# Routing of two batches chosen together, and the last batch's steps placed anew, in a mixture-of-experts kernel

**Trace summary.** The page is one execution under the profiler, slowest core; times in us unless marked ns, Lnnn a source line. Parts: engine busy times, 40 slices in busy tenths (PEclk is TensorE's granted clock), DMA queues, the critical chain, the costliest instruction groups (busy, mean ns, idle before and its releaser), DMA issues.

```text
span 208.7 us, 4445 instructions
## 1 busy us (share of the span) xinstructions
PE 181.1 (87%) x1256; PEld 163.1 (78%) x1256; DVE 154.1 (74%) x620; ACT 106.9 (51%) x279; POOL 110.8 (53%) x132
## 2 busy tenths in 40 slices
PE   2994999697599999999999999998899559879891
PEld 2883899596479899999999999998787347667681
DVE  0797787987746998778897977777047997789652
ACT  2479743321027467565657777775003556855431
POOL 1468724777507807777987777745301031434650
PEclk9999555555569999999999999999999996789998
DMA  6999200111024424423212232210165100000113
GB/s 159 334 412 354 86 3 13 51 54 60 31 64 104 103 53 94 104 85 109 65 47 71 79 98 83 67 38 28 38 201 169 35 2 0 0 0 3 50 50 100
DMA packets 16462, 18.24 MB, mean 87 GB/s; under 512 B 2443, under 2 KB 13963, under 8 KB 16424
## 3 DMA queue, kind: packets, MB, share of 16 engines
q1 hardware_dynamic: 14168, 13.28, 22.3%
q0 software_dynamic: 2272, 4.69, 6.6%
HBM read 12.23 MB, written 6.73 MB: 91 GB/s over the span
## 4 chain that ended last, share of the span: by engine, by line
PE 60%; DVE 22%; DMA 6%; ACT 5%; issue 3%; POOL 2%; DVEq 0%; SPq 0%
PE bank L770 12%; PE bank L753 7%; PE bank L761 6%; PE bank L755 6%; PE bank L754 6%; DMA yb<-y_rows 4%; PE bank L682 3%; DVE xg L1389 3%; PE bank L664 3%; DVE stats L1105 3%; PE bank L672 2%; PE bank L738 2%; PE bank L583 2%; PE bank L839 2%; PE bank L650 2%
## 5 line engine op out<-in xcount | busy, mean ns | idle before, releaser
L541 POOL DMA_INDIRECT y_rows<-ys,dst_row x39 | 37.7, 967 | 16.0 <-DVE ys L1327 8.0
L520 POOL DMA_INDIRECT slots<-xr,pos x32 | 31.4, 981 | 24.2 <-ACT xr L940 15.3
L481 POOL TENSOR_TENSOR rstd<-ve,power 128x4 f32<-128x4 f32 x16 | 17.4, 1088 | 39.4 <-DVE ve L1114 39.1
L770 PE MATMUL bank<-down_sb,hid_t 128*128 (+1 forms) x234 | 32.6, 275 | 1.3 <-ACT hid_t L990 1.3
L770 PEld LDWEIGHTS bank<-down_sb,hid_t 128*128 128x128 f32 (+1 forms) x234 | 29.2, 191 | 2.5 <-issue 1.8
L753 PE MATMUL bank<-up_hi,rows_hi 128*128 x78 | 28.6, 367 | 0.5 <-issue 0.2
L990 ACT ACTIVATE hid_t<-bank 128x384 f32<-128x384 f32 x39 | 19.2, 493 | 16.4 <-PE bank L761 16.4
L755 PE MATMUL bank<-up_hi,rows_lo 128*128 x78 | 25.2, 323 | 0.0
L754 PE MATMUL bank<-up_sb,rows_hi 128*128 x78 | 25.1, 322 | 0.0
L986 ACT ACTIVATE xk<-bank 128x352 f32<-128x352 f32 x39 | 18.1, 464 | 13.1 <-PE bank L755 11.1
L1327 DVE COPY ys<-bank 128x128 f32<-128x128 f32 x39 | 11.3, 291 | 14.4 <-PE bank L770 13.8
(11 more groups left out here) (183 smaller groups left out, 384.9 us busy)
## 6 DMA issues: line engine op xcount, KB each, us to landing
up_sb<-in_up_t SPq DMA_DIRECT2D x4, 704.0 KB, 8.4
xb<-slots SPq DMA_DIRECT2D x39, 65.0 KB, 1.9
yb<-y_rows SPq DMA_DIRECT2D x3, 512.0 KB, 4.6
xg<-in_x SPq DMA_DIRECT2D x4, 256.0 KB, 5.1
down_sb<-in_down_t SPq DMA_DIRECT2D x1, 1024.0 KB, 12.4
out_rows<-xh SPq DMA_DIRECT2D x4, 256.0 KB, 2.3
y_rows<-ys,dst_row POOLq DMA_INDIRECT x39, 2.4
slots<-in_spare_rows SPq DMA_DIRECT2D x8, 65.0 KB, 2.5
```

Of the source, the lines that this page charges most:

```text
L520: pool.indirect_dma_start(out=slots_dram, out_offset=bass.IndirectOffsetOnAxis(ap=pos[:, n, at:at + 1], axis=0), in_=xr[n][:, t, :], in_of ...
L541: pool.indirect_dma_start(out=y_dram, out_offset=bass.IndirectOffsetOnAxis(ap=dst_row[:, b:b + 1], axis=0), in_=ys[b % RING][:], in_offset ...
L770: last = mm(ht_bank[par][:, HP:HP + D], hid_t[par][0:kk, c * P:(c + 1) * P], down_sb[0:kk, c, bass.ds(e, 1), :].rearrange("p o c -> p (o c)"),
```

**Old kernel.**

- median of 3 runs: 210.73 us (208.94 to 211.39)
- the profiled execution: 210.56 us, span 208.7 us
- PE busy: 181.1 us (87%)
- DVE busy: 154.1 us (74%)
- ACT busy: 106.9 us (51%)
- POOL busy: 110.8 us (53%)
- chain that ended last: PE 60%; DVE 22%; DMA 6%; ACT 5%

**Reference program.**

```python
def _L0_ffn_ref(x, norm_scale, w_router, w_up, w_down):
    skip = x
    xn = rms_norm(x, norm_scale)
    scores = jnp.einsum('bsd,ed->bse', xn, w_router)      # 8 experts
    _, ids = jax.lax.top_k(scores, TOP_K)                  # 2 of them
    probs = jax.nn.softmax(scores, axis=-1)
    c = jnp.take_along_axis(probs, ids, axis=-1)
    h = jnp.einsum('bsd,ehd->bseh', xn, w_up)              # 2 x 352
    val, gate = jnp.split(h, 2, axis=-1)
    h = val * jax.nn.silu(gate)
    y = jnp.einsum('bseh,edh->bsed', h, w_down)
    yk = jnp.take_along_axis(y, ids[..., None], axis=2)
    return jnp.sum(yk * c[..., None], axis=2) + skip

x = x + _L0_xattn_ref(ctx, ctx, _layernorm(x), wi, mask)   # attention to 77 context rows
x = x + _L0_ffn_ref(_layernorm(x), norm_scale, w_router, w_up, w_down)
x = x + _L1_xattn_ref(_layernorm(x), ctx, mask2, W, diagonal)
x = x + _L1_ffn_ref(_layernorm(x), W_r, W_k, W_v, mu_r, mu_k)
```

**Change tried.** Batches 2 and 3 are chosen, ranked and given their slots in one pass of double width (`width`, `chosen`); batch 2 waits for the router scores of batch 3. The statistics of batch 3 go into rounds 2 to 5 of the loop, one piece each, instead of all into round 2. `list_taken(1)` moves from round 3 to 6, the four list steps from rounds 4 to 7 to rounds 7 to 10, the writing of the last list and its products from round 10 to 13, and the shift for the last norm from round 5 to 8, which puts the four ACT norms of batch 3 into rounds 9 to 12. The table `FRONT` has new numbers.

```diff
-LIST_AT = 1, 10
-LAST_STATS, LIST_STEPS, LAST_NORM = 2, 4, 5
+LIST_AT = 1, 13
+LAST_STATS, TAKEN_AT, LAST_NORM, LIST_STEPS = 2, 6, 8, 7
...
-    s=(11.4, 12.9, 19.5, 33.7),
+    s=(8.6, 10.9, 15.7, 30.0),
...
-    res=(22.4, 26.1, 39.1, 46.4),
+    res=(21.4, 30.7, 40.2, 42.2),
...
-    router=(26.2, 32.2, 43.1, 49.6),
+    router=(25.0, 35.6, 44.3, 45.9),
...
-    choose=(28.9, 36.4, 48.0, 52.1),
-    rank=(31.9, 39.2, 51.1, 54.9),
-    pos=(32.5, 40.2, 51.6, 55.5),
-    d0=(33.1, 43.7, 55.3, 65.9),
+    choose=(26.7, 37.4, 48.2),
+    rank=(29.7, 41.2, 51.4),
+    pos=(30.2, 41.7, 51.9),
+    d0=(30.9, 42.5, 54.1, 64.7),
...
-    d7=(42.4, 52.9, 64.5, 75.1),
-    total=(42.6, 51.4, 55.5),
-    count=(43.2, 54.7),
-    list=(43.8, 56.0),
+    d7=(41.1, 51.7, 63.3, 73.9),
+    total=(42.8, 51.7, 52.2),
+    count=(43.4, 52.4),
+    list=(44.0, 53.0),
...
+        def chosen(n):
+
+            return min(n, TOGETHER)
+
+        def width(n):
+            return B * G - n * G if n == TOGETHER else G
...
             def dispatch(n, j):
 
                 if j == 0:
-                    pool.wait_ge(s["pos_done"], n + 1)
+                    pool.wait_ge(s["pos_done"], chosen(n) + 1)
...
+            def last_stats(i):
+
+                n = B - 1
+                if i < 2:
+                    dve.wait_ge(s["x1"], n + 1)
+                    for t in range(2 * i, 2 * i + 2):
+                        last = v.bn_stats(stats[n][:, t, :], x1[n][:, t, :])
+                    st_step(last)
+                elif i == 2:
+                    for t in range(G):
+                        last = v.bn_aggr(mv[n][:, t, :], stats[n][:, t, :])
+                    st_step(last)
+                else:
+                    v.tensor_scalar(ve[n][:, 1], mv[n][:, :, 1], 1.0 + RMS_EPS, LN_EPS * RMS_EPS, ALU.mult, ALU.add)
+                    v.tensor_scalar(ve[n][:, 0], mv[n][:, :, 1], LN_EPS, None, ALU.add).then_inc(s["ve2"], 1)
...
-                dve.wait_ge(s["rt"], n + 1)
...
+                dve.wait_ge(s["rt"], n + w // G)
...
-                if b == LAST_STATS:
-                    a_stats2(B - 1)
-                if b == LAST_STATS + 1:
+                if LAST_STATS <= b < LAST_STATS + 4:
+                    last_stats(b - LAST_STATS)
+                if b == TAKEN_AT:
                     list_taken(1)
```

More of the change, by code:

```diff
@@ L36 @@
 STAGE_BATCH = (1, 2, 3)
+TOGETHER = 2
 def full_blocks(pairs):
@@ L62 @@
 FRONT = dict(
-    stats=(4.6, 6.8, 9.5, 11.0),
-    t_x=(5.8, 8.6, 10.5, 14.3),
+    stats=(4.6, 6.8, 9.0, 10.5),
+    t_x=(5.8, 7.7, 10.0, 18.7),
     setup=(6.2,),
[L66 to L69, removed]
-    setup_c=(8.4,),
[L71 to L74, removed]
-    s=(11.4, 12.9, 19.5, 33.7),
-    hi=(12.6, 13.4, 17.8, 18.6, 19.3, 20.6, 21.4, 25.4),
-    mask=(12.7, 14.2, 20.8, 35.0),
@@ L78 @@
[L78 to L85, removed]
-    res=(22.4, 26.1, 39.1, 46.4),
[L87 to L90, removed]
-    router=(26.2, 32.2, 43.1, 49.6),
-    shift2=(27.2, 31.5),
@@ L93 @@
-    xn=(27.5, 31.8),
-    choose=(28.9, 36.4, 48.0, 52.1),
-    rank=(31.9, 39.2, 51.1, 54.9),
-    pos=(32.5, 40.2, 51.6, 55.5),
-    d0=(33.1, 43.7, 55.3, 65.9),
[L98 to L103, removed]
-    d7=(42.4, 52.9, 64.5, 75.1),
-    total=(42.6, 51.4, 55.5),
-    count=(43.2, 54.7),
-    list=(43.8, 56.0),
-    spread=(46.6,),
@@ L109 @@
-    wlist=(47.7,),
-    lo_dve=(31.7, 33.0, 33.9),
+    rstd0=(6.2, 8.4, 10.6, 12.1),
+    set_s=(6.8,),
+    xt=(6.9, 8.8, 11.1, 19.8),
+    std=(7.3, 9.5, 11.7, 15.2),
+    set_s_sb=(7.7,),
+    setup_c=(8.4,),
+    s=(8.6, 10.9, 15.7, 30.0),
+    mask=(11.9, 13.4, 17.6, 31.8),
+    set_v=(12.4,),
+    hi=(12.6, 17.2, 18.0, 20.4, 21.2, 21.9, 22.7, 23.5),
+    lo=(13.5, 18.1, 19.8, 21.5, 23.2),
+    exp=(13.5, 15.0, 25.4, 33.4),
+    q=(14.1, 21.2, 28.1, 32.0),
+    setup_k1=(14.8,),
+    f=(15.3, 19.0, 33.2, 35.0),
@@ new lines @@
+    set_v_sb=(16.5,),
+    prev=(17.4, 31.5, 42.4),
+    t_pr=(17.8, 23.8, 34.5, 37.1),
+    pt=(18.9, 24.8, 35.5, 38.2),
+    pv=(19.7, 26.5, 38.0, 39.6),
+    res=(21.4, 30.7, 40.2, 42.2),
+    stats2=(22.6, 35.9, 46.6),
+    t_x1=(22.9, 33.6, 41.5, 43.5),
+    x1t=(24.2, 34.8, 42.6, 44.5),
+    router=(25.0, 35.6, 44.3, 45.9),
+    rstd_x=(24.9, 38.7, 52.9),
+    shift2=(26.2, 40.1),
+    choose=(26.7, 37.4, 48.2),
+    xn=(26.9, 40.4),
+    rank=(29.7, 41.2, 51.4),
+    pos=(30.2, 41.7, 51.9),
@@ L111 @@
+    d0=(30.9, 42.5, 54.1, 64.7),
+    d1=(32.2, 43.8, 55.5, 66.0),
+    d2=(33.5, 45.1, 56.8, 67.3),
+    d3=(34.8, 46.4, 58.1, 68.6),
+    d4=(36.1, 47.7, 59.4, 69.9),
+    d5=(37.4, 49.0, 60.7, 71.2),
+    d6=(39.8, 50.4, 62.0, 72.5),
+    d7=(41.1, 51.7, 63.3, 73.9),
+    total=(42.8, 51.7, 52.2),
+    count=(43.4, 52.4),
+    list=(44.0, 53.0),
+    spread=(47.4,),
+    wlist=(51.2,),
+    lo_dve=(25.1, 29.4, 34.1),
 )
@@ L275, in build @@
         x1 = each("x1", [P, G, D])
-        xr = each("xr", [P, G, XW])
+        xr_late = sb("xr_late", [P, 2 * G, XW])
+        xr = [*each("xr", [P, G, XW], n=2), xr_late[:, 0:G], xr_late[:, G:2 * G]]
         xn = [buf[:, :, 0:D] for buf in xr]
@@ L293, in build @@
         hot16 = route("hot16", dt=F16)
-        pos_m = sb("pos_m", [P, K, G * E])
-        pos = sb("pos", [P, B, K * G], I32)
+        pos_m = sb("pos_m", [P, K, 2 * G * E])
+        pos = [sb(f"pos{n}", [P, K * G * (2 if n == 2 else 1)], I32) for n in range(3)]
         stages = len(STAGE_BATCH)
@@ L346, in build @@
         tr_bank, pr_bank, sort_bank, route_bank = banks[4], banks[5], banks[6], banks[7]
-        rank_psum = sort_bank[:, 0:G * E].rearrange("p (t e) -> p t e", e=E)
-        route_psum = route_bank[:, 0:G * E].rearrange("p (t e) -> p t e", e=E)
+        rank_psum = sort_bank[:, 0:2 * G * E].rearrange("p (t e) -> p t e", e=E)
+        route_psum = route_bank[:, 0:2 * G * E].rearrange("p (t e) -> p t e", e=E)
+        def chosen(n):
+            return min(n, TOGETHER)
+        def width(n):
+            return B * G - n * G if n == TOGETHER else G
         total_psum = [banks[i // 2][:, H + i * E:H + (i + 1) * E] for i in range(stages)]
@@ L518, in dispatch @@
                     pool.wait_ge(s["xn"], n * G + t + 1)
-                at = k * G + t
+                at = k * width(chosen(n)) + (n - chosen(n)) * G + t
                 pool.indirect_dma_start(
-                    out=slots_dram, out_offset=bass.IndirectOffsetOnAxis(ap=pos[:, n, at:at + 1], axis=0),
+                    out=slots_dram, out_offset=bass.IndirectOffsetOnAxis(ap=pos[chosen(n)][:, at:at + 1], axis=0),
                     in_=xr[n][:, t, :], in_offset=None,
@@ L677, in router @@
                 if n:
-                    pe.wait_ge(s["sc_read"], n)
+                    pe.wait_ge(s["sc_read"], chosen(n))
                 else:
@@ L681, in router @@
                 for t in range(G):
-                    last = mm(route_psum[:, t, :], tile_t(xt, n, t), router_c[:], start=True, stop=True)
+                    last = mm(route_psum[:, (n - chosen(n)) * G + t, :], tile_t(xt, n, t), router_c[:], start=True, stop=True)
                 last.then_inc(s["rt"], 1)
@@ L694, in rank_before @@
                     pe.wait_ge(s["pos_done"], n)
-                mm(rank_psum, ones_pp, each_tile(home_part), start=True, stop=False, skip_group_check=True)
+                w = width(n)
+                mm(rank_psum[:, 0:w], ones_pp, each_tile(home_part, w), start=True, stop=False, skip_group_check=True)
                 for t in range(n * G):
-                    mm(rank_psum, ones_pp, each_tile(hot16[:, t, :]), start=False, stop=False, skip_group_check=True)
+                    mm(rank_psum[:, 0:w], ones_pp, each_tile(hot16[:, t, :], w), start=False, stop=False, skip_group_check=True)
             def rank(n):
                 pe.wait_ge(s["hot_done"], n + 1)
-                for t in range(G - 1):
-                    mm(rank_psum[:, t + 1:G], ones_pp, each_tile(hot16[:, n * G + t, :], G - 1 - t),
+                w = width(n)
+                for t in range(w - 1):
+                    mm(rank_psum[:, t + 1:w], ones_pp, each_tile(hot16[:, n * G + t, :], w - 1 - t),
                        start=False, stop=False, skip_group_check=True)
-                mm(rank_psum, before, hot16[:, n * G:(n + 1) * G, :], start=False, stop=True,
+                mm(rank_psum[:, 0:w], before, hot16[:, n * G:n * G + w, :], start=False, stop=True,
                    skip_group_check=True).then_inc(s["rank_mm"], 1)
             def total(i):
-                pe.wait_ge(s["hot_done"], STAGE_BATCH[i] + 1)
-                if i:
+                pe.wait_ge(s["hot_done"], chosen(STAGE_BATCH[i]) + 1)
+                if i == 1:
                     pe.wait_ge(s["list_done"], 1)
-                    pe.wait_ge(s["counted"], i)
                 else:
-                    pe.wait_ge(s["sm"], 3)
+                    pe.wait_ge(s["sm"], 3 + i // 2)
                 tiles = (STAGE_BATCH[i] + 1) * G
@@ L1181, in a_choose @@
```

(28 more changed lines are left out.)

**Forecast.** The expert loop, a chain of PE work at 2.07 us a block, was taken to set the end. Start -2.1, statistics -1.0 and stop +4.0 gave +0.9, 211.6 us, trimmed to 211.2 for the front's order; range 208.0 to 213.5.

**After the run.** New time over old: 1.0198, so slower.

| | before | after |
|---|---|---|
| median | 210.61 us (208.94 to 211.39) | 214.52 us (212.43 to 217.13) |
| ratio | | 1.0198, 95% interval 1.0135 to 1.0261 |
| the profiled execution | 210.56 us, span 208.7 | 213.82 us, span 212.0 |
| PE busy | 181.1 us | 181.4 us |
| DVE busy | 154.1 us | 152.2 us |

The changed kernel is about 2% slower.

A forecast was written before the change was run, and what follows sets the result against it.

The forecast's parts named there:

- The start of the loop: End of the front: choosing batches 2 and 3 together frees PE earlier, block 0's rows become the limit; about 2.1 us gained.
- The statistics in four pieces: Early loop: batch 3's statistics, split in four, fit into DVE's idle time instead of stretching one block; about 1.0 us gained.
- The stop before block 17: Later loop: batch 3's norm moved from block 5 to 8 delays block 17's rows; PE stands still about 4 us.
- The sum: Whole kernel: -2.1 - 1.0 + 4.0 = +0.9 us, 211.6; the front's order may give a little more, so 211.2.
- Scatters catch up: Later loop: scatters start later too, but catch up; no size of their own was given.
- The other side: Front gains its full 3 us, stop before block 17 is only 2 us; ends at 208.7; no chance of its own.

**Why the prediction was wrong.**

The main cause of the measured loss is that the last batch's norm moved from round 8 in place of 5, and the last list to round 13 in place of 10, while block 17 stayed where it was. Its rows come too late: TensorE stands still for 3.93 us and then works at half clock for 3.4 us. With both put back two rounds and all else kept, the changed kernel took 207.34 us, 0.991 of the kernel before, instead of 1.020. With the norm alone moved in the old kernel the time rose from 209.6 to 215.22 us, ratio 1.023, so the norm was enough for the loss; with the norm alone put back in the changed kernel the ratio was 0.996.

Point by point, against what was forecast (211.2 us, range 208.0 to 213.5; measured 214.52, outside it):

- **The start of the loop**: forecast 2.1 us earlier, limited by the dispatches of batch 1 and no longer by PE. It was 2.45 us earlier (56.96 for 59.41), and PE did wait for the load. The mechanism was right. The size is less firm: the forecast's own numbers, 59.4 and 57.1, make 2.3, and in two more traces with the old front the loop started at 58.0, only 1.1 us later than the changed kernel's.
- **The statistics in four pieces**: forecast 1.0 us less. From the rows of block 4 to those of block 16 the loop took 26.01 us for 26.91, 0.90 less. Right.
- **The stop before block 17**: forecast about 4 us. The last dispatch started 14.0 us after the rows of block 10, and the rows of block 17 were taken 5.6 us after it, where 14.1 and 5.2 were forecast. The step from block 16 to 17 grew from 2.07 to 6.18 us, 4.1 more. The mechanism and the size were right. But the forecast named the norm as its only cause. With the norm alone put back to round 6 a stop of 1.95 us stayed: the load then left 1.1 us after the last list was written, and took 3.01 us instead of 1.86, which makes some 1.1 us of that stop. The list alone, moved in the old kernel, cost 0.9%. In the changed kernel the list was written at 91.30, before the last dispatch had started (91.63), so the dispatches came last and hid it.
- **The sum** (-2.1 - 1.0 + 4.0) is the step that failed: it priced each wait of TensorE at its own length and took the work behind it at the speed of before. Behind the stop, two steps took 5.94 us where they had taken 4.17, at a mean granted clock of 0.71, a mix of the two levels of 1.2 and 2.4 GHz: products with the up weights took 0.49 us each while the clock was at 0.50, and 0.32 once it was back at 1.00. That is 1.8 us more. Behind the new wait for the first rows (1.87 us) the first four blocks took 8.10 us for 6.66, at a mean clock of 0.75 for 0.89: 1.4 us more, which took back over half of what the front had gained. Both terms were missing, 3.2 us together, about the distance between 211.2 and 214.5. The term behind the stop is confirmed by filling the stop, as told below. The size of the other is partly chance: four blocks took 7.46 and 7.62 us in two more traces with the old front and no such wait, and 7.67, 8.25 and 9.87 us in three more with the new front and a wait of 1.86 to 2.62 us. What holds for either choice of trace is that front and first four blocks together gained about 1 us or less in the changed kernel (rows of block 4 at 65.06, for 65.48 to 66.07), where 2.1 had been forecast.
- **Scatters catch up**: right. They ran without a pause until 139.9 us, then waited for blocks again; the last one started 0.57 us after the last copy, as before.
- **The other side**, that front and stop would come out 3 and 2 us: the front gave 2.45 us and the stop took 4.1, so it did not come about.

That the slow blocks were the clock's was seen by filling the stop with 34 products of 0.11 us: the stop stayed (6.64 us from block 16 to 17), but the two steps behind it were 2.25 and 2.08 us instead of 3.05 and 2.89. Its time (213.97 us, ratio 1.0135 to 1.0314) was too spread to show the gain. The Trainium skill, page "TensorE: Matmul & The Clock Gate", section "HAM oscillation — how this bites in real kernels", says that a wait for a DMA can send TensorE back to its lower clock, so that the products after it start slow; the trace agrees (the clock was 1.00 up to the stop and 0.66 on average from 97.2 to 102.2 us), except that the products of the first 1.3 us behind the stop still ran at 1.00.

What stays open: the back part, which the change does not touch, took 1.0 us less in the one trace of the changed kernel; whether more warming products at the head gain anything (the ratio was 0.008 lower with eight more, with overlapping intervals, and the first four blocks took 0.5 us less); and why the load of block 17 took 3.01 us in the kernel with the norm alone put back.

**What to carry to other kernels.**

When a step is moved later in a loop to spare the engine it runs on, count forward from its last output, through the dispatches, the landing and the load, to the round that needs it; here 5.6 us passed between the last dispatch and the rows. Do the same for every other thing that this load waits for, since a second limit can sit right behind the first: moving the norm back alone left a stop of 1.95 us, and the list alone, moved in the old kernel, cost 0.9%. And price a stop of TensorE with the clock behind it: here the step grew by 4.1 us and the two steps behind it by another 1.8, and with the norm alone moved in the old kernel by 4.2 and another 2.9.

**What the runs showed of the hardware.**

- Behind a stop of 3.93 us the granted clock was 0.50 from about 98.6 to 102.0 us; it fell 1.3 us after TensorE had resumed. With eight more warming products at the head the stop was 3.24 us and the clock fell as well. With the norm alone moved in the old kernel the stop was 4.04 us, the clock fell at about 97.8 us, still within the stop, and rose at about 104.6. Behind stops of 1.95 us (norm put back) and 1.15 us (list moved alone) it did not fall, and the next steps were 2.29 and 2.27 us.
- Just ahead of the first rows, products ran at 0.50 in the changed kernel and in those with the old front. Where TensorE then waited for the rows, the rise to 1.00 came late: 4.1 us after the first rows with a wait of 1.87 us (changed kernel), but 1.5 to 2.3 us after them in three traces with the old front, where it did not wait. With eight more products in that gap, the clock was full when the rows came (at 56.45 us).
- How late it came was not set by the length of the wait. With norm and list put back TensorE waited 2.60 us, and the rise came about 3.1 us after the first rows; with the norm alone put back it waited 2.62 us, and the rise came about 9.0 us after them. The first four blocks took 7.67 us in the one and 9.87 us in the other.
